# Decoder layer on one core: the sum of the two mix halves in self-attention moves from VectorE to GpSimd

## The chip, the cores and the metric

The kernel runs on one core of a Trainium2 chip, in one launch. The metric is the device time of that core in microseconds. The time before is a median of 1246.19 us over 3 runs (1243.86 to 1247.3).

## The reference, cut to what matters

One decoder layer over x of shape (16, 256, 128): self-attention, cross-attention to a context of 64 rows, and a feed-forward layer of 8 experts, each on a layernorm of x and added to x. The change lies in the self-attention:

```python
q = rmsnorm(rope(h @ w_qc @ w_qup), g_qnorm)        # 8 heads of 64
k = rmsnorm(rope(h @ w_k), g_knorm);  v = h @ w_v
kc, vc = mean of k, v over blocks of 32 positions
comp_out = softmax([q kc, sink]) vc                 # blocks that lie behind the query
sel_out  = softmax(q k, over the selected old blocks) v
sw_out   = softmax([q k, within a window of 64, sink]) v
g = sigmoid(q @ w_gate + b_gate);  g = g / max(sum(g), 1e-6)
mixed = g[0] * comp_out + g[1] * sel_out + g[2] * sw_out
x = x + (mixed in two groups @ w_out_group) @ w_out
```

The sum of the two middle results, each weighted per query and head, is the step that moves.

## The kernel before, in words

The program has three phases: self-attention over the 16 batch elements, cross-attention over them, then the experts. Each engine runs its own list of instructions, written out by hand in the order in which it is to run; semaphores are the only ties between the lists. No planner sets the order.

In the self-attention each batch element b is one round of eight heads (`h`, 0 to 7), and three elements are in work at once. While TensorE, ScalarE and VectorE do scores, exponentials and value products of element b, the tail of element b - 1 (normalising, mixing and projecting) and the front of b + 1 and b + 2 (layernorm, queries, keys, rope) are laid between its heads. The tail runs 17 times, with `b1` from 0 to 16: the first one, in round 0, works on an empty element, and the last one stands after the loop.

The mix is step `j == 3` of `dve_tail` (L1742 on), at head 3 of a round. `OT` holds, for four head pairs, the value products of the old blocks (columns 0 to 255) and of the window (columns 256 to 511), not yet normalised. TensorE spreads the weights of the queries into PSUM (`X` and `Y`, `pe_tail` j 3 and 3.5). VectorE multiplies `OT` by them, four products of 128x512 (L1745, counted by `cb_used`), and then adds the window's half to the old blocks' half, in place in `mixm` (L1748, 128 partitions of 4x256 f32, counted by `mix_ready`). TensorE's output projection (`pe_tail` j 5, L1803 and L1808) waits for `mix_ready` at head 7; VectorE adds its result to x (L1753) at the end of the round.

On VectorE these follow the sum at once: `kc` of `dve_front` (L1379 to L1383: `ks`, the sums over key blocks; `kc`, 8 elements, which adds the high and low parts; `kcg`), in rounds 0 to 14; then step `j == 0` of the tail (L1717 to L1720: `n`, `dx`); then `hTlo` (L1330), in rounds 0 to 13, which needs ScalarE's `hThi` (L1524). ScalarE makes the exponential of `dx` (L1760) before `hThi`, in that order. On TensorE, the V product (L1479) waits for the fourth of the mix's products, and the transposes of `hn` (L1438) wait for ScalarE's copy of V (L1543).

GpSimd has four things to do per round (`gpsimd`, L2050): `pool_rstd`, the reciprocal root for the layernorm of element b + 2; `pool_rope`, four products; and two `pool_norms`, powers of 16 and 2 elements. All of it reads and writes SBUF tiles. After its loop it makes masks and constants that the later phases wait for (`cross_masks`, `experts_consts`, counted by `consts_ready`).

Of the kernel before, what the change touches and what calls it, by code (L numbers as in the profile page):

```python
# [33 lines left out]
ALU = mybir.AluOpType  # L34
# [45 lines left out]
def bc(ap, axis, n):  # L80

    ap = ap.unsqueeze(axis)
    shape = list(ap.shape)
    shape[axis] = n
    return ap.broadcast_to(shape)
# [228 lines left out]
class Experts:  # L314
# [159 lines left out]
    def gpsimd(self, pool):  # L474
        k = self.k
        for t in range(self.NT):
            b = t % self.OBUF
            pool.wait_ge(self.o_ready, t + 1)
            for s in range(2):
                pool.indirect_dma_start(k.y_dram[:, :], bass.IndirectOffsetOnAxis(ap=self.idu[:, t % (2 * self.OBUF), s:s + 1], axis=0),  # L480
                                        self.ost[:, b, s, :], None, bounds_check=2 * self.N - 1, oob_is_err=False)\
                    .then_inc(self.sent[b], 16)
# [650 lines left out]
class SelfAttention:  # L1133
# [449 lines left out]
    def pool_norms(self, pool, n, ready, heads):  # L1583
        pool.wait_ge(ready.sem, ready.value(n, 1))
        half = self.k.minus_half[:, 0:2 * (heads.stop - heads.start)].rearrange("p (s h) -> p s h", s=2)
        pool.tensor_tensor(self.rq[:, :, heads], self.ms[:, :, heads], half, ALU.pow).then_inc(self.rq_ready.sem, 1)

    def pool_query_norms(self, pool, n):
        self.pool_norms(pool, n, self.msq_ready, slice(0, self.H))

# [114 lines left out]
    def dve_tail(self, dve, b1, par, j):  # L1705
        k, H, D = self.k, self.H, self.D
        st = self.tail_steps
        nm = self.nm[:, par].rearrange("p w s h -> p w (s h)")
        L = [self.LB[:, w * 256:(w + 1) * 256].rearrange("p (s j r) -> p s j r", s=2, r=32)[:, :, :, 0:2]
             .rearrange("p s j u -> p s u j") for w in range(2)]  # L1710
        sh = lambda t: t.rearrange("p (s u j) -> p s u j", s=2, u=2)
        if j == 0:
            st = self.dx_steps
            st.start(b1)


            dve.tensor_tensor(self.n12[:, 0, :], nm[:, self.OLD, :], nm[:, self.WIN, :], ALU.min)  # L1717
            st.done(dve.tensor_tensor(self.n12[:, 1, :], nm[:, self.WIN, :], nm[:, self.SINK, :], ALU.min))
            for a in range(2):
                last = dve.tensor_tensor(self.dx[:, 2 * a:2 * a + 2, :], bc(self.n12[:, a, :], 1, 2),  # L1720
                                         nm[:, a:a + 2, :], ALU.subtract)
            last.then_inc(self.dx_ready.sem, 1)
        if j == 2:
            st.start(b1)
            dve.wait_ge(self.ea_ready.sem, self.ea_ready.value(b1, 1))
            dve.wait_ge(self.L_ps.sem, self.L_ps.value(b1, 1))
            for i, (e, w) in enumerate(((0, self.OLD), (1, self.WIN), (2, self.WIN))):
                last = dve.tensor_tensor(sh(self.pl[:, i, :]), sh(self.ea[:, e, :]), L[w], ALU.mult)
            st.done(last)
            dve.tensor_tensor(self.LL[:, 0, :], self.pl[:, 0, :], self.pl[:, 1, :], ALU.add)  # L1730
            st.done(dve.tensor_tensor(self.LL[:, 1, :], self.pl[:, 2, :], self.ea[:, 3, :], ALU.add))
            st.done(dve.reciprocal(self.LL[:, :, :], self.LL[:, :, :]))
            st.done(dve.scalar_tensor_tensor(self.rr[:, :, :], self.LL[:, :, :], self.CS, self.gate[:, par, 1:3, :],
                                             ALU.mult, ALU.mult))
            dve.tensor_tensor(self.co[:, 0:2, :], self.ea[:, 0:2, :], bc(self.rr[:, 0, :], 1, 2), ALU.mult)
            st.done(dve.tensor_tensor(self.co[:, 2, :], self.ea[:, 2, :], self.rr[:, 1, :], ALU.mult))
            st.done(dve.tensor_tensor(self.co[:, 1, :], self.co[:, 1, :], self.co[:, 2, :], ALU.add))
            c = self.co[:, 0:2, :].rearrange("p w (s h) -> p s w h", s=2)
            hi, lo = (self.cs[:, :, 16 * a:16 * a + 16].rearrange("p s (w h) -> p s w h", w=2) for a in range(2))
            st.done(dve.tensor_copy(hi, c))  # L1740
            dve.tensor_tensor(lo, c, hi, ALU.subtract).then_inc(self.cs_ready.sem, 1)
        if j == 3:  # L1742
            for p in range(4):
                dve.wait_ge(self.cb_ps.sem, self.cb_ps.value(b1, p + 1))
                dve.tensor_tensor(self.mixm[:, p, :], self.OT[:, par, p, :], (self.X, self.Y)[p % 2], ALU.mult)\  # L1745
                    .then_inc(self.cb_used.sem, 1)
            dve.wait_ge(self.cb_used.sem, self.cb_used.value(b1, 4))
            dve.tensor_tensor(self.mixT, self.mixT, self.mixm[:, :, 256:512], ALU.add)\  # L1748
                .then_inc(self.mix_ready.sem, 1)
        if j == 6:  # L1750
            dve.wait_ge(self.y_ps.sem, self.y_ps.value(b1, 1))
            x = k.x_all[:, bass.ds(b1 * 2 + (k.tile0 - 2), 2), :]
            dve.tensor_tensor(x, x, self.X[:, 2 * P:].rearrange("p (s d) -> p s d", s=2), ALU.add)\  # L1753
                .then_inc(self.x_done.sem, 1)
# [295 lines left out]
    def gpsimd(self, pool):  # L2050
        pool.wait_ge(self.k.self_small, 16 * self.k.SELF_SMALL)
        self.pool_rope(pool, 0)
        self.pool_query_norms(pool, 0)
        self.pool_key_norms(pool, 0)
        self.k.self_pool_windows(pool)
        self.k.self_pool_select(pool)
        pool.memset(self.OT[:, :, :, :], 0.0)
        pool.memset(self.LT[:, :], 0.0).then_inc(self.k.consts_ready, 1)
        self.pool_rstd(pool, 1)
        self.pool_rope(pool, 1)  # L2060
        self.pool_query_norms(pool, 1)
        self.pool_key_norms(pool, 1)
        pool.wait_ge(self.k.cleared, 2)
        for b in range(0, self.k.B - 2):
            self.pool_rstd(pool, b + 2)
            self.pool_rope(pool, b + 2)
            self.pool_query_norms(pool, b + 2)
            self.pool_key_norms(pool, b + 2)
        self.k.cross_masks(pool)
        self.k.experts_consts(pool)  # L2070

# [523 lines left out]
```

## Time and profile before

| what | us |
|---|---|
| median of the runs | 1246.19 (1243.86 to 1247.3) |
| the profiled execution | 1246.47 |
| its span | 1244.6 |
| TensorE busy | 1036.7 (83%) |
| VectorE busy | 890.7 (72%) |
| ScalarE busy | 566.0 (45%) |
| GpSimd busy | 309.4 (25%) |
| L1748, the sum, 17 times | 1.224 each (median) |

The self-attention loop takes the first 45% of the span (its sum L1748 runs first at 86.2 us and last at 551.4). A busy share is an average over three phases with different limits, and says little on one of them; what sets the pace of the loop is to be read from its own stretch, in order of time. A time column of a timeline row is the start, the second the length, from the start of the first instruction to the end of the last where a row merges several.

### The profile page before, as it was taken

What the parts mean: (1) busy time and instruction counts of PE and PEld (TensorE: products, weight loads), DVE (VectorE), ACT (ScalarE), POOL (GpSimd) and SP (SyncE); (2) the same over time, 40 slices, a digit from 0 to 9 for tenths busy, and PEclk for the clock granted to TensorE, in tenths of its full rate; (3) what the DMA queues carried; (4) which work ended last, traced back from release to release, by engine and by line L of the source; (5) the groups of instructions that cost most, each with busy time, mean ns of one, the idle gap of its engine ahead of it and who ended that gap; (6) DMA issues with size and microseconds to landing.
All of it is one profiled execution on the core that took longest, in us unless ns stands there. A gap on an engine that the chain in (4) does not pass through costs nothing.

```text
span 1244.6 us, 34085 instructions
## 1 busy us (share of the span) xinstructions
PE 1036.7 (83%) x13538; PEld 745.9 (60%) x13538; DVE 890.7 (72%) x3218; ACT 566.0 (45%) x1285; POOL 309.4 (25%) x406
## 2 busy tenths in 40 slices
PE   2589999999999999876888888888788887299991
PEld 1367777777777777653555555555455554199991
DVE  5579999999999998654777777777777764234444
ACT  1245555555555555322555444444445453065550
POOL 6322122222122222000000303131312113345552
PEclk9989999999999999986988888888888887599996
DMA  4000000000000019990000000000000000122225
GB/s 120 1 2 10 2 10 2 11 2 11 2 10 11 2 36 230 206 176 5 2 2 1 19 2 19 1 19 2 19 4 17 8 13 17 41 69 81 76 62 202
DMA packets 61242, 47.47 MB, mean 38 GB/s; under 512 B 6317, under 2 KB 55376, under 8 KB 60576
## 3 DMA queue, kind: packets, MB, share of 16 engines
q1 hardware_dynamic: 56496, 36.71, 13.5%
q0 software_dynamic: 4592, 8.60, 2.1%
q8 instruction: 110, 1.80, 0.6%
q14 instruction: 44, 0.36, 0.1%
HBM read 17.57 MB, written 28.64 MB: 37 GB/s over the span
## 4 chain that ended last, share of the span: by engine, by line
DVE 52%; PE 36%; issue 4%; POOL 2%; ACT 2%; SPq 2%; DMA 2%; POOLq 0%; DVEq 0%; ACTq 0%
PE ps L380 6%; DVE x_mneg L779 4%; PE ps L769 4%; PE ps L687 4%; PE ps L850 4%; DVE x_mneg L778 3%; DVE a_mneg L1619 3%; DVE a_mixm L1745 3%; DVE a_mneg L1622 2%; PE ps L819 2%; PE ps L763 1%; DVE a_mixm L1748 1%; PE ps L368 1%; PE ps L369 1%; PE ps L370 1%
## 5 line engine op out<-in xcount | busy, mean ns | idle before, releaser
L839 ACT ACTIVATE x_E<-ps 128x512 f32<-128x512 f32 x256 | 152.5, 608 | 73.8 <-PE ps L819 71.5
L778 DVE TENSOR_REDUCE x_mneg<-ps 128x1 f32<-128x192 f32 x256 | 90.0, 352 | 101.0 <-PE ps L763 99.9
L769 PE MATMUL ps<-x_QM,x_KT 32*128 32x256 f16 (+2 forms) x768 | 108.1, 251 | 23.5 <-DVE x_QM L804 12.3
L779 DVE TENSOR_REDUCE x_mneg<-ps 128x1 f32<-128x320 f32 x256 | 122.7, 479 | 0.0
L769 PE MATMUL ps<-x_KT,x_QT 24*128 24x192 f16 (+1 forms) x512 | 109.0, 296 | 0.8 <-issue 0.8
L1672 ACT ACTIVATE a_E<-ps 128x512 f32<-128x512 f32 x128 | 77.9, 609 | 57.6 <-PE ps L1664 57.6
L769 PEld LDWEIGHTS ps<-x_QM,x_KT 32*128 32x128 f16 x768 | 55.0, 96 | 64.6 <-DVE x_QM L804 21.0
L480 POOL DMA_INDIRECT expert_rows<-f_ost,f_idu x78 | 76.7, 983 | 66.3 <-DVE f_ost L449 53.0
L1702 ACT COPY a_OT<-ps 128x448 f32<-128x448 f32 x65 | 34.6, 532 | 124.2 <-PE ps L1683 124.2
L1579 POOL TENSOR_TENSOR a_rope<-a_qraw,rope_sb 128x144 f32<-128x144 f32 x32 | 15.9, 497 | 297.0 <-ACT a_sq L1535 297.0
L1664 PE MATMUL ps<-a_QT,a_KT 128*128 128x64 f16 (+2 forms) x1280 | 80.1, 211 | 0.0
L850 PE MATMUL ps<-x_E,x_V 128*10 128x256 f32 (+2 forms) x1560 | 79.2, 342 | 0.8 <-ACT x_E L839 0.8
L819 PE MATMUL ps<-maskk_x,identB 128*128 128x64 bf16 (+1 forms) x768 | 78.0, 214 | 0.0
L763 PE MATMUL ps<-maskq_x,identB 128*128 128x128 bf16 x512 | 76.3, 235 | 0.0
L380 PE MATMUL ps<-W2f,f_h 128*128 x624 | 75.9, 275 | 0.0
L1683 PE MATMUL ps<-a_E,a_V 128*64 128x64 f32 (+2 forms) x1300 | 74.2, 262 | 0.1
L380 PEld LDWEIGHTS ps<-W2f,f_h 128*128 128x128 f32 x624 | 72.7, 192 | 0.4
L1110 POOL TENSOR_TENSOR x_rstd<-x_ve,minus_half 128x2 f32<-128x2 f32 x16 | 11.3, 705 | 247.6 <-DVE x_ve L628 247.6
L446 DVE TENSOR_TENSOR f_o<-ps,b_all 128x256 f32<-128x256 f32 x39 | 16.5, 424 | 72.6 <-issue 64.2
L309 POOL DMA_INDIRECT sorted_rows<-r_rows,r_posu x64 | 62.7, 979 | 20.7 <-issue 20.7
L1664 PEld LDWEIGHTS ps<-a_QT,a_KT 128*128 128x128 f16 x1280 | 67.8, 99 | 0.1
L411 ACT ACTIVATE f_h<-ps,b_sb 128x256 f32<-128x256 f32 x156 | 61.4, 475 | 5.8 <-PE ps L370 1.7
(363 smaller groups left out, 2746.9 us busy)
## 6 DMA issues: line engine op xcount, KB each, us to landing
sorted_rows<-pad_row SPq DMA_DIRECT2D x8, 2080.0 KB, 27.8
f_xs<-sorted_rows SPq DMA_DIRECT2D x39, 130.0 KB, 2.2
f_y<-expert_rows SPq DMA_DIRECT2D x4, 1024.0 KB, 6.1
ffn_raw<-in_L_ffn_W_dram SPq DMA_DIRECT2D x8, 256.0 KB, 2.7
out_dram<-f_y SPq DMA_DIRECT2D x8, 256.0 KB, 5.3
expert_rows<-f_ost,f_idu POOLq DMA_INDIRECT x78
sorted_rows<-r_rows,r_posu POOLq DMA_INDIRECT x64, 2.3
ctx_all<-in_ctx_dram SPq DMA_DIRECT2D x1, 512.0 KB, 6.6
```

The source lines that it names most:

```text
L380: last = pe.matmul(k.ps[:, 6 + g, s * P:(s + 1) * P], self.h32[:, g, c, s * P:(s + 1) * P], w2, start=(c == 0 and s == 0), stop=(c == self ...
L480: pool.indirect_dma_start(k.y_dram[:, :], bass.IndirectOffsetOnAxis(ap=self.idu[:, t % (2 * self.OBUF), s:s + 1], axis=0), self.ost[:, b, ...
L763: last = pe.matmul(self.s_bank(h)[:, at:at + P], self.k.identB[:, :], self.k.maskq_x[:, :], start=False, stop=True, skip_group_check=True)
L769: pe.matmul(out, weights, moving, start=start, stop=False, skip_group_check=True)
L778: dve.tensor_reduce(m[:, 0:1], S[:, 0:192], AX.X, ALU.max, negate=True)
L779: dve.tensor_reduce(m[:, 1:2], S[:, 192:512], AX.X, ALU.max, negate=True)\
L819: last = pe.matmul(self.t_bank(h)[:, at:at + n], self.k.identB[:, :], self.k.maskk_x[:, m:m + n], start=False, stop=True, skip_group_check ...
L839: act.activation(self.E32[:, u % 2, h % 4, :], self.t_bank(h), ACT.Exp).then_inc(self.exp_done.sem, 1)
L850: last = pe.matmul(self.o_bank(half)[32 * j:32 * j + self.VW, (u % 2) * 256 + q0:(u % 2 + 1) * 256], self.V32[:, par, c, 4 * u + j, :], se ...
L1664: last = pe.matmul(T[:, at:at + n], self.KT[:, par, part, k0:k0 + P], self.QT[:, par, h, q0:q0 + n], start=False, stop=(part == 0), skip_g ...
L1672: act.activation(self.E32[:, h, :], self.t_bank(h), ACT.Exp).then_inc(self.exp_done.sem, 1)
L1683: last = pe.matmul(self.O[D * j:D * j + D, w * 256 + q0:w * 256 + q0 + n], self.V32[:, par, o, :], self.E32[:, 2 * p + j, at:at + n], star ...
```

## The change

GpSimd does the sum of the two halves. It leaves step 3 of `dve_tail` and becomes `pool_mix`, which waits for the same four counts of `cb_used` and counts the same `mix_ready`. In GpSimd's loop it stands between `pool_rstd` and `pool_rope`; the loop now runs over all 16 rounds, with the older steps left out in the last two, and the seventeenth sum follows it, ahead of the masks and constants. Data, shapes and TensorE's and ScalarE's lists are the same.

```diff
+    def pool_mix(self, pool, b1):
+
+        pool.wait_ge(self.cb_used.sem, self.cb_used.value(b1, 4))
+        pool.tensor_tensor(self.mixT, self.mixT, self.mixm[:, :, 256:512], ALU.add).then_inc(self.mix_ready.sem, 1)
+
@@ dve_tail, j == 3
                 dve.tensor_tensor(self.mixm[:, p, :], self.OT[:, par, p, :], (self.X, self.Y)[p % 2], ALU.mult)\
                     .then_inc(self.cb_used.sem, 1)
-            dve.wait_ge(self.cb_used.sem, self.cb_used.value(b1, 4))
-            dve.tensor_tensor(self.mixT, self.mixT, self.mixm[:, :, 256:512], ALU.add)\
-                .then_inc(self.mix_ready.sem, 1)
@@ gpsimd
         pool.wait_ge(self.k.cleared, 2)
-        for b in range(0, self.k.B - 2):
-            self.pool_rstd(pool, b + 2)
-            self.pool_rope(pool, b + 2)
-            self.pool_query_norms(pool, b + 2)
-            self.pool_key_norms(pool, b + 2)
+        for b in range(self.k.B):
+            if b + 2 < self.k.B:
+                self.pool_rstd(pool, b + 2)
+            self.pool_mix(pool, b)
+            if b + 2 < self.k.B:
+                self.pool_rope(pool, b + 2)
+                self.pool_query_norms(pool, b + 2)
+                self.pool_key_norms(pool, b + 2)
+        self.pool_mix(pool, self.k.B)
         self.k.cross_masks(pool)
         self.k.experts_consts(pool)
```

VectorE's list at head 3 of a round, before; the second row is the four products, the third the sum:

```order
L1325 TENSOR_SCALAR a_hn<-x_all,a_mv,a_rstd 128x128 x2
L1745 TENSOR_TENSOR a_mixm<-a_OT,ps 128x512 x4
L1748 TENSOR_TENSOR a_mixm<-a_mixm 128x4x256
L1379 TENSOR_REDUCE a_ks<-a_KT 128x16
L1381 TENSOR_TENSOR a_kc<-a_ks 128x8
L1382 TENSOR_SCALAR a_kcg<-a_kc 128x8
L1383 SCALAR_TENSOR_TENSOR a_kcg<-a_kc,a_kcg 128x8
L1717 TENSOR_TENSOR a_n<-a_nm 128x16
L1718 TENSOR_TENSOR a_n<-a_nm 128x16
L1720 TENSOR_TENSOR a_dx<-a_n,a_nm 128x32 x2
L1330 TENSOR_TENSOR a_hTlo<-ps,a_hThi 128x256
```

The same place now (line numbers from `pool_norms` on are 2 to 6 higher in the changed file):

```order
L1325 TENSOR_SCALAR a_hn<-x_all,a_mv,a_rstd 128x128 x2
L1750 TENSOR_TENSOR a_mixm<-a_OT,ps 128x512 x4
L1379 TENSOR_REDUCE a_ks<-a_KT 128x16
L1381 TENSOR_TENSOR a_kc<-a_ks 128x8
L1382 TENSOR_SCALAR a_kcg<-a_kc 128x8
L1383 SCALAR_TENSOR_TENSOR a_kcg<-a_kc,a_kcg 128x8
L1722 TENSOR_TENSOR a_n<-a_nm 128x16
L1723 TENSOR_TENSOR a_n<-a_nm 128x16
L1725 TENSOR_TENSOR a_dx<-a_n,a_nm 128x32 x2
L1330 TENSOR_TENSOR a_hTlo<-ps,a_hThi 128x256
```

The sum is gone and `ks` stands right behind the products; nothing else moved.

GpSimd's list in the last round that has its older steps, and behind the loop, before:

```order
L1569 TENSOR_TENSOR a_rstd<-a_ve,minus_half 128x2
L1579 TENSOR_TENSOR a_rope<-a_qraw,rope_sb 128x9x16
L1580 TENSOR_TENSOR a_rope<-a_qraw,rope_sb 128x9x16
L1579 TENSOR_TENSOR a_rope<-a_qraw,rope_sb 128x9x16
L1580 TENSOR_TENSOR a_rope<-a_qraw,rope_sb 128x9x16
L1586 TENSOR_TENSOR a_rq<-a_ms,minus_half 128x2x8
L1586 TENSOR_TENSOR a_rq<-a_ms,minus_half 128x2
L2431 MEMSET maskq_x 128x128
```

The same place now:

```order
L1591 TENSOR_TENSOR a_mixm<-a_mixm 128x4x256
L1579 TENSOR_TENSOR a_rope<-a_qraw,rope_sb 128x9x16
L1580 TENSOR_TENSOR a_rope<-a_qraw,rope_sb 128x9x16
L1579 TENSOR_TENSOR a_rope<-a_qraw,rope_sb 128x9x16
L1580 TENSOR_TENSOR a_rope<-a_qraw,rope_sb 128x9x16
L1586 TENSOR_TENSOR a_rq<-a_ms,minus_half 128x2x8
L1586 TENSOR_TENSOR a_rq<-a_ms,minus_half 128x2
L1591 TENSOR_TENSOR a_mixm<-a_mixm 128x4x256 x3
L2437 MEMSET maskq_x 128x128
```

A sum stands ahead of the rope products of each round, and the three last sums (rounds 14, 15 and the one after the loop) stand ahead of the masks.

## Rows read from the trace of the kernel before

**Rows 1.** The page: the chain that ended last, by engine and by line.
```profile
DVE 52%; PE 36%; issue 4%; POOL 2%; ACT 2%; SPq 2%; DMA 2%; POOLq 0%; DVEq 0%; ACTq 0%
PE ps L380 6%; DVE x_mneg L779 4%; PE ps L769 4%; PE ps L687 4%; PE ps L850 4%; DVE x_mneg L778 3%; DVE a_mneg L1619 3%; DVE a_mixm L1745 3%; DVE a_mneg L1622 2%; PE ps L819 2%; PE ps L763 1%; DVE a_mixm L1748 1%; PE ps L368 1%; PE ps L369 1%; PE ps L370 1%
```

**Rows 2.** Busy time by stretch: stretch, us, engines, clock, DMA.
```profile
295.00:325.00 30.00, 28.87 (x447) 21.52 (x444) 27.35 (x91) 15.57 (x34) 6.18 (x7) 1.00 0.01 2
```

**Rows 3.** VectorE's timeline, one round: start, us, engine, line, operation, idle before.
```profile
292.89 2.47 DVE L1745 TENSOR_TENSOR a_mixm<-a_OT,ps 128x512 f32<-128x512 f32 x4
295.40 1.23 DVE L1748 TENSOR_TENSOR a_mixm<-a_mixm 128x1024 f32<-128x1024 f32 x1
296.54 0.68 DVE L1379 TENSOR_REDUCE a_ks<-a_KT 128x16 f32<-128x512 f16 x1
297.25 0.17 DVE L1381 TENSOR_TENSOR a_kc<-a_ks 128x8 f32<-128x8 f32 x1
...
298.03 0.29 DVE L1720 TENSOR_TENSOR a_dx<-a_n,a_nm 128x32 f32<-128x32 f32 x2
298.91 0.42 DVE L1330 TENSOR_TENSOR a_hTlo<-ps,a_hThi 128x256 f16<-128x256 f32 x1 [0.58 <-ACT a_hThi L1524]
```

**Rows 4.** The same round's timeline, TensorE and ScalarE.
```profile
295.42 0.20 PE L1479 MATMUL ps<-aKV_hi,a_hThi 128*128 128x64 f16 x1
...
297.38 0.34 ACT L1543 ACTIVATE a_V<-ps 128x192 f32<-128x192 f32 x1
...
297.82 0.44 PE L1438 MATMUL ps<-identF,a_hn 128*128 128x128 f32 x2
...
298.52 0.35 ACT L1524 CAST a_hThi<-ps 128x256 f16<-128x256 f32 x1
```

**Rows 5.** Timelines of VectorE and GpSimd at the powers of that round.
```profile
307.19 0.17 DVE L1341 TENSOR_SCALAR a_ms<-a_ms 128x16 f32<-128x16 f32 x1
...
307.67 0.82 DVE L1351 TENSOR_TENSOR a_rope<-a_qraw,rope_sb 128x288 f32<-128x288 f32 x2
...
307.45 3.55 POOL L1586 TENSOR_TENSOR a_rq<-a_ms,minus_half 128x16 f32<-128x16 f32 x2 [0.19 <-DVE a_ms L1341]
```

**Rows 6.** GpSimd's groups by line: shapes, count, busy us, mean ns, idle before.
```profile
L1579 POOL TENSOR_TENSOR a_rope<-a_qraw,rope_sb 128x144 f32<-128x144 f32 x32 | 15.9, 497 | 297.0 <-ACT a_sq L1535 297.0
L2167 POOL TENSOR_SCALAR_AFFINE_SELECT spread<-spread 128x1024 f16<-128x1024 f16 x2 | 2.3, 1150 | 0.1
L300 POOL TENSOR_TENSOR r_rows<-r_top,r_zr 128x8 f32<-128x8 f32 x8 | 1.7, 210 | 0.6
```

**Rows 7.** Timelines of VectorE and GpSimd in the setup, first `kc`.
```profile
37.61 0.69 DVE L1379 TENSOR_REDUCE a_ks<-a_KT 128x16 f32<-128x512 f16 x1 [2.66 <-ACT a_KT L1558]
38.33 0.57 DVE L1381 TENSOR_TENSOR a_kc<-a_ks 128x8 f32<-128x8 f32 x1
...
34.27 4.61 POOL L2147 TENSOR_SCALAR_AFFINE_SELECT select<-select 128x2048 f16<-128x2048 f16 x2
```

**Rows 8.** The timeline at head 4 and 5 of the last round.
```profile
533.91 1.22 DVE L1748 TENSOR_TENSOR a_mixm<-a_mixm 128x1024 f32<-128x1024 f32 x1
...
535.34 0.29 DVE L1720 TENSOR_TENSOR a_dx<-a_n,a_nm 128x32 f32<-128x32 f32 x2
...
535.82 0.58 ACT L1672 ACTIVATE a_E<-ps 128x512 f32<-128x512 f32 x1
...
536.75 0.10 PEld L1656 LDWEIGHTS ps<-maskk_a,identB 128*128 128x128 bf16 x1
```

**Rows 9.** The timeline after the loop, VectorE.
```profile
551.37 1.22 DVE L1748 TENSOR_TENSOR a_mixm<-a_mixm 128x1024 f32<-128x1024 f32 x1
...
556.99 0.42 DVE L1753 TENSOR_TENSOR x_all<-x_all,ps 128x256 f32<-128x256 f32 x1 [4.39 <-PE ps L1808]
557.45 0.48 DVE L622 BATCH_NORM_STATS2 x_stats<-x_all 128x6 f32<-128x128 f32 x2
```

**Rows 10.** GpSimd's timeline: the first and the last of the masks and constants.
```profile
490.17 0.20 POOL L2431 MEMSET maskq_x<- 128x128 bf16 x1
...
494.05 0.28 POOL L2147 TENSOR_SCALAR_AFFINE_SELECT upto<-upto 128x64 f32<-128x64 f32 x1
```

## The prediction

> **What bounds the kernel now.** I read the page's chain of waits first: VectorE holds 52% of it and TensorE 36%, GpSimd 2% [rows 1]. The table by stretch then says what the chain is like where the change sits. In a 30 us stretch of the self-attention loop VectorE is busy 27.35 us, TensorE 28.87, GpSimd 6.18, and the granted clock is 1.00, which is 2.4 GHz throughout [rows 2]. Both big engines look full, so the timeline has to tell which one sets the pace. On VectorE one round reads as an unbroken line: four products of the mix, the sum L1748 (1.23 us), then the key-block sums `ks`, `kc` and `kcg`, then `n` and `dx`, and only then a wait, 0.58 us, for ScalarE's `hThi` [rows 3]. That wait is not slack: ScalarE makes the exponential of `dx` just ahead of `hThi`, in its own order, so VectorE waits for the echo of its own `dx`. VectorE is the pace of rounds 0 to 12 or 13; everything that it does between two rounds is on the path.
>
> Call T the end of the fourth product, 292.89 + 2.47 = 295.36 in the round shown [rows 3]. Before the change `kc` ends at 297.25 + 0.17 = 297.42, which is T + 2.06.
>
> **What is removed.** Seventeen sums of 1.22 us on VectorE. The nearest reading would be 17 x 1.22 = 20.8 us gained. It isn't that, for two reasons worked out next: something else caps the gain, and the add, once on GpSimd, holds up the very instructions that move forward into its place.
>
> **The cap.** Even if the add vanished, `hTlo` cannot start with its operands missing. TensorE's V product starts at 295.42, when the fourth product has freed its bank; behind it stand the value products, ScalarE's copies, V at 297.38, and then the transposes of `hn` at 297.82 to 298.26; after them `hThi` could start at about 298.31 instead of 298.52 [rows 4]. None of these waits for the sum. So the most that a round can gain here is 0.21 us.
>
> **What is added.** One 128x1024 f32 sum on GpSimd, released by the same semaphore. GpSimd starts 0.09 us after a VectorE result (VectorE L1341 ends at 307.36, GpSimd L1586 starts at 307.45) [rows 5]. Its two-input rows: 128x8 takes 0.210 us and 128x144 takes 0.497 [rows 6]. That is 0.287 us for 136 elements, 2.11 ns each, so 0.21 + 1016 x 0.00211 = 2.35 us for 1024. No row shows the operation itself, so from both sides: the one-input 128x1024 select takes 1.15 us; the rope row scaled in proportion, 0.497 x 1024/144, gives 3.53 [rows 6]. I take 2.3, on the straight line through the two-input rows, and keep both ends.
>
> The Trainium skill has a time for this operation, on the page GPSIMD Engine Reference, section 3.1: 4497 ns on GpSimd against 2293 ns on VectorE for a 2048-element f32 add. Half of that is 2.25 us, an estimate from that page, and would take about 0.7 us off the sum below.
>
> **What it does to VectorE.** With the add gone, `ks` starts at once, and `kc` comes up at about T + 0.63, in the middle of GpSimd's add (T + 0.09 to T + 2.4). The trace has this meeting once, in the setup: `ks` (0.69 us) runs through GpSimd's select undisturbed, but the 8-element `kc` behind it takes 0.57 us instead of 0.17 and ends at 38.90, where the select ends at 38.88 [rows 3, 7]. So a small two-input sum on VectorE waits for the end of a GpSimd instruction that reads on. I take the same here: `kc` ends 0.02 us after the add, at T + 0.09 + 2.30 + 0.02 = T + 2.41, against T + 2.06 before. **That is 0.35 us later in each round, not 1.22 us earlier.** Everything behind it (`kcg`, `n`, `dx`, ScalarE's exponential, `hThi`, `hTlo`) moves by the same, because VectorE's line has no hole before `hTlo`.
>
> There is a row that speaks against it. During GpSimd's 3.55 us of powers, two of VectorE's two-input L1351, of 288 elements each, take 0.82 us together [rows 5], which leaves no room for a wait. Those powers have 16 and 2 elements, so they spend little of their time reading; the add reads nearly all the time, as the select does. I side with the setup's row.
>
> The Trainium skill, SBUF — State Buffer, section Who interferes with whom, says that a VectorE instruction with two SBUF inputs and a GpSimd instruction that reads SBUF exclude each other for the whole instruction, and that a reduction never contends. On `ks` and `kc` the setup agrees; on the powers the measured 0.82 us does not. By that rule the sum below stays as it is.
>
> **The sum,** against the profiled execution (1246.47 us, 1.87 around a span of 1244.6; the median of the runs is 1246.19, so 0.3 lower):
> - Rounds 0 to 13 have both `kc` and `hTlo`: 14 x 0.35 = 4.9 us. Round 14 has `kc` but no `hTlo`, and TensorE leads by then: nothing.
> - Round 15 has no `kc`; there `dx` meets the add. T is 533.87, the add would end near 536.26, `dx` near 536.4 instead of 535.63. ScalarE's exponential of `dx` stands before the score exponential that started at 535.82 and ends at 536.40; it would end near 537.2, and TensorE's next scores, at 536.75, wait for its bank [rows 8]: 0.5 us.
> - The tail: nothing covers the last sum. It ended at 551.37 + 1.22 = 552.59 [rows 9]; T is 551.34, GpSimd would end at 551.34 + 0.09 + 2.30 = 553.73: 1.1 us.
> - GpSimd's masks and constants for the later phases, done at 490.17 to 494.33 (4.16 us) [rows 10], now stand behind the last sum and end 4.2 us after it. VectorE asks for them when it starts `x_stats`, at 557.45, which is 4.9 us after the sum's end [rows 9]. Covered by 0.7 us: nothing; without that cover, at most the 4.2.
> - GpSimd's other work keeps its place: the reciprocal roots stand before the sum, the rope products and the powers come at the round's end (the powers at 307.45, [rows 5]), and GpSimd is idle between.
>
> 4.9 + 0.5 + 1.1 = 6.5, so 1246.47 + 6.5 = 1253.0 us. With the add at 2.2 us a round loses 0.25 and the sum is 4.9 us; at 2.5 it is 0.55 and 9.7. The break-even is an add of about 1.95 us.
>
> **Rivals.**
> 1. *No hold-up, not slower.* VectorE's short sums slip between GpSimd's reads, as L1351 does beside the powers, or the add is as short as the select. Then the cap decides: 14 x 0.21 = 2.9 gained. With the add at 2.3 the tail gives back 1.1 and the time is 1244.7; with 1.15 the tail is even and it is 1243.5. For it: [rows 5]. Against: [rows 7]. 13%.
> 2. *The cap is no cap, faster.* Were ScalarE's and TensorE's line ahead of `hThi` itself paced by VectorE, the 1.22 us would come through: 1246.5 - 14 x 1.22 + 1.1 = 1230.5. For it: the chain runs through L1748, 1% of the span [rows 1]. Against: nothing in [rows 4] waits for it. It also needs rival 1's free passage. 4%.
> 3. *The add is longer,* in proportion to the rope row, 3.53 us. A round loses 1.58: 22.1, the last round about 1.7, the tail 2.3: 1272.6. For it: GpSimd's per-element time is seen at 144 elements only. Against: 128x8 already takes 0.21, so most of a short row is fixed. 6%.
>
> **Chances.** The forecast has 77%, with its own range of 1249.5 to 1257.5 (the add between 2.15 and 2.55 us, and the spread of the runs shown, 1243.9 to 1247.3). To leave no more than two in ten outside I go a little below, 1247.5 to 1258. A change under 0.3%, 3.7 us, can't be told from none here. Slower by more: nearly all of the forecast's share and all of the third rival's, 79%. Within: the first rival and the forecast's lower edge, 16%. Faster: the second rival and a little of the first, 5%.
>
> **What would show it.** In the profile of the changed kernel: GpSimd's sum at 2.2 to 2.5 us, starting about 0.1 us after the fourth product; `kc` at about 1.8 us instead of 0.17, ending with the sum; `ks` unchanged at 0.68; the spacing of rounds up by 0.35 us; `dx` of the last round stretched; TensorE's L1803 at the tail released by GpSimd, 1.1 us later. If `kc` stays at 0.17, the hold-up is wrong and the time is near 1244; if `hTlo` then comes earlier by over a microsecond, the cap is wrong too.

## The result and the profile after

The changed kernel takes 1256.47 us, a median of 4 runs (1255.53 to 1259.77), against 1245.84 of the kernel before in the same rounds (4 runs, 1243.86 to 1247.3). The ratio is 1.01, with a 95% interval of 1.0087 to 1.0113. By the medians it is 10.6 us slower; 1253.0 was predicted. The two medians alone give a ratio of 1.0085, a little below that interval; against the larger sets of the kernel before that ran beside the experiments (medians 1245.3 and 1245.58) the difference is 11.2 and 10.9 us.

The profiled execution of the changed kernel is its longest, 1259.77 us with a span of 1258.1. Its three others are 3.2 to 4.2 us shorter, so not everything that differs between the two traces belongs to the change.

First the changed kernel's page: the chain that ended last, by engine and by line, and GpSimd's new group.

```profile
DVE 52%; PE 35%; issue 4%; POOL 2%; ACT 2%; SPq 2%; DMA 2%; POOLq 0%; DVEq 0%; ACTq 0%
PE ps L380 5%; DVE x_mneg L779 4%; PE ps L769 4%; PE ps L687 4%; PE ps L850 4%; DVE x_mneg L778 3%; DVE a_mneg L1624 3%; DVE a_mixm L1750 3%; DVE a_mneg L1627 2%; PE ps L819 2%; DVE a_kc L1381 2%; PE ps L763 1%; PE ps L368 1%; PE ps L370 1%; PE ps L369 1%
...
L1591 POOL TENSOR_TENSOR a_mixm<-a_mixm 128x1024 f32<-128x1024 f32 x17 | 40.2, 2362 | 200.0 <-DVE a_mixm L1750 200.0
```

Where the sum stood in the chain [rows 1], `kc`, a sum of 8 elements, now has 2% of the span. GpSimd's own share is no larger than before: what it costs is booked on VectorE.

The busy time of the stretch of [rows 2], now:

```profile
295.00:325.00 30.00, 28.26 (x434) 20.94 (x432) 27.42 (x89) 15.31 (x34) 8.56 (x8) 1.00 0.01 2
```

VectorE has lost an instruction of 1.22 us and is as busy as before, 27.42 against 27.35 us. A busy engine can be an engine that waits inside an instruction.

One round of the changed kernel in order of time, VectorE's line with GpSimd's and TensorE's rows among it (start, us, engine, line, operation, and the idle time before with its releaser); it answers to [rows 3 to 5]:

```profile
296.91 2.48 DVE L1750 TENSOR_TENSOR a_mixm<-a_OT,ps 128x512 f32<-128x512 f32 x4
299.30 0.68 DVE L1379 TENSOR_REDUCE a_ks<-a_KT 128x16 f32<-128x512 f16 x1
299.46 2.37 POOL L1591 TENSOR_TENSOR a_mixm<-a_mixm 128x1024 f32<-128x1024 f32 x1 [9.67 <-DVE a_mixm L1750]
300.01 1.84 DVE L1381 TENSOR_TENSOR a_kc<-a_ks 128x8 f32<-128x8 f32 x1
...
302.47 0.29 DVE L1725 TENSOR_TENSOR a_dx<-a_n,a_nm 128x32 f32<-128x32 f32 x2
...
303.35 0.42 DVE L1330 TENSOR_TENSOR a_hTlo<-ps,a_hThi 128x256 f16<-128x256 f32 x1 [0.58 <-ACT a_hThi L1524]
303.69 0.68 DVE L1624 TENSOR_REDUCE a_mneg<-ps 128x4 f32<-128x512 f32 x1
...
308.66 0.73 PE L1487 MATMUL ps<-a_QT,a_kcg 128*32 128x512 f16 x8
309.45 0.49 POOL L1579 TENSOR_TENSOR a_rope<-a_qraw,rope_sb 128x144 f32<-128x144 f32 x1 [7.62 <-ACT a_sq L1535]
309.61 0.36 DVE L1640 TENSOR_TENSOR a_nm<-a_mst 128x16 f32<-128x16 f16 x1
...
310.03 0.28 PE L1646 MATMUL ps<-ident,a_mst 128*128 128x128 f16 x2 [0.65 <-DVE a_nm L1640]
```

T, the end of the fourth product, is 296.91 + 2.48 = 299.39 here. The sum starts 0.07 us after T and ends at 301.83; `kc` begins 0.55 us into it and ends at 301.85. That is T + 2.46, against T + 2.06 before: 0.40 us late. `dx` (T + 3.08 against T + 2.67), `hTlo` (T + 3.96 against T + 3.55) and the maxima behind it carry the same 0.41 on.

Then comes a meeting that the prediction doesn't have. `nm`, the last of the short instructions that TensorE's transposes wait for, adds two halves of 16 elements and takes 0.36 us instead of 0.17. The first rope product starts just ahead of it, and the two end together, at 309.94 and 309.97. The same place of the kernel before, and the maxima of head 5 with TensorE's scores ahead of them:

```profile
298.90 0.30 PE L1612 MATMUL ps<-a_KT,a_QT 128*64 128x128 f16 x4
299.25 0.69 DVE L1619 TENSOR_REDUCE a_mneg<-ps 128x4 f32<-128x512 f32 x1
...
304.64 0.73 PE L1487 MATMUL ps<-a_QT,a_kcg 128*32 128x512 f16 x8
305.18 0.17 DVE L1635 TENSOR_TENSOR a_nm<-a_mst 128x16 f32<-128x16 f16 x1
305.41 0.28 PE L1641 MATMUL ps<-ident,a_mst 128*128 128x128 f16 x2
305.43 0.49 POOL L1579 TENSOR_TENSOR a_rope<-a_qraw,rope_sb 128x144 f32<-128x144 f32 x1 [19.64 <-ACT a_sq L1535]
```

There `nm` was done at 305.35, before the rope product began. Counted from T, the rope product stands at 10.07 before and 10.06 after: ScalarE's squares release it, and those follow TensorE's line. `nm` moved from 9.82 to 10.22, into it. TensorE's transposes wait for `nm`, so the 0.19 us is on the path. Before the change TensorE was done with its L1487 at 305.37 and `nm` at 305.35: the two engines reached this point together, as far as the profile can tell (the ends of matmuls are modelled). Now TensorE is done at 309.39, T + 10.0 as before, and then sits 0.65 us until `nm` is there; 0.04 us of that was there before. So what a round loses can be read at this one wait.

Over all rounds, the fourth products of rounds 0 and 13, before:

```profile
83.54 2.58 DVE L1745 TENSOR_TENSOR a_mixm<-a_OT,ps 128x512 f32<-128x512 f32 x4 [0.40 <-PE ps L1796]
...
472.12 2.47 DVE L1745 TENSOR_TENSOR a_mixm<-a_OT,ps 128x512 f32<-128x512 f32 x4
```

and after:

```profile
83.29 2.58 DVE L1750 TENSOR_TENSOR a_mixm<-a_OT,ps 128x512 f32<-128x512 f32 x4 [0.31 <-PE ps L1798]
...
479.79 2.48 DVE L1750 TENSOR_TENSOR a_mixm<-a_OT,ps 128x512 f32<-128x512 f32 x4
```

From the end of one to the end of the other, thirteen rounds take 474.59 - 86.12 = 388.47 before and 482.27 - 85.87 = 396.40 after. That is 7.93 us, **0.61 us a round** where 0.35 was predicted: 0.42 by the sum and 0.19 by the rope product.

The last round and the tail of the changed kernel, which answer to [rows 8 to 10]:

```profile
544.19 2.35 POOL L1591 TENSOR_TENSOR a_mixm<-a_mixm 128x1024 f32<-128x1024 f32 x1 [29.43 <-DVE a_mixm L1750]
544.32 2.38 DVE L1725 TENSOR_TENSOR a_dx<-a_n,a_nm 128x32 f32<-128x32 f32 x2
...
561.80 2.34 POOL L1591 TENSOR_TENSOR a_mixm<-a_mixm 128x1024 f32<-128x1024 f32 x1 [15.26 <-DVE a_mixm L1750]
564.29 1.19 PE L1805 MATMUL ps<-a_VW,a_pcT 128*128 128x256 f32 x2 [3.29 <-POOL a_mixm L1591]
566.67 0.28 POOL L2153 TENSOR_SCALAR_AFFINE_SELECT upto<-upto 128x64 f32<-128x64 f32 x1
569.39 0.48 DVE L622 BATCH_NORM_STATS2 x_stats<-x_all 128x6 f32<-128x128 f32 x2
```

`dx` of the last round is held to the sum's end, as forecast. In the tail TensorE now waits for GpSimd, and the masks and constants are done at 566.95, 2.4 us before `x_stats` starts.

The two spans differ by 13.5 us. From one fourth product to the next, the rounds up to 13 make 7.93 of it and the step to round 14 another 0.53. From there to the last round the time grows by 2.02, from there to the tail's last product by 0.15, from that to `x_stats` by 1.56, and the phases behind `x_stats` by 1.5; the changed kernel ends its first mix 0.25 us earlier. The run with the last sum on VectorE, below, tells most of what belongs to the change.

### The profile page after: what moved, and what is told of

The parts are those of the page before. It is cut to its first block, busy times and chain, and to the rows that moved or that the text cites. A ratio compares the mean times of both kernels' runs of the same rounds, so it can differ in the third digit from the quotient of the medians.

```text
span 1258.1 us, 34085 instructions
## 1 busy us (share of the span) xinstructions
PE 1042.5 (83%) x13538; PEld 749.9 (60%) x13538; DVE 899.3 (71%) x3201; ACT 566.2 (45%) x1285; POOL 347.7 (28%) x423
## 4 chain that ended last, share of the span: by engine, by line
DVE 52%; PE 35%; issue 4%; POOL 2%; ACT 2%; SPq 2%; DMA 2%; POOLq 0%; DVEq 0%; ACTq 0%
PE ps L380 5%; DVE x_mneg L779 4%; PE ps L769 4%; PE ps L687 4%; PE ps L850 4%; DVE x_mneg L778 3%; DVE a_mneg L1624 3%; DVE a_mixm L1750 3%; DVE a_mneg L1627 2%; PE ps L819 2%; DVE a_kc L1381 2%; PE ps L763 1%; PE ps L368 1%; PE ps L370 1%; PE ps L369 1%
## 5 line engine op out<-in xcount | busy, mean ns | idle before, releaser
L1591 POOL TENSOR_TENSOR a_mixm<-a_mixm 128x1024 f32<-128x1024 f32 x17 | 40.2, 2362 | 200.0 <-DVE a_mixm L1750 200.0
```

## The experiments

The theory: the sum's reads on GpSimd hold up VectorE's short two-input sums, first `kc`, and by the lateness that follows also `nm`. Its rivals: the sum is late in itself and something waits for it; what counts is that GpSimd is active at all; or the moved order on VectorE costs the time. A second question is whether the sum's 1.22 us on VectorE was on the path at all. Each edit is against the changed kernel unless it says otherwise. Times of the kernel before beside them are medians of 23 runs (1245.3) and, from the half sum on, of 27 (1245.58).

**The sum where nothing meets it.** GpSimd waits for `dx` before it adds; the seventeenth sum is VectorE's again.

```diff
 def pool_mix(self, pool, b1):
+    pool.wait_ge(self.dx_ready.sem, self.dx_ready.value(b1 + 1, 1))
     pool.wait_ge(self.cb_used.sem, self.cb_used.value(b1, 4))
```

> GpSimd's sum waits for dx as well, so it starts behind kc and n (about T + 1.5 us, T being the end of the fourth product of the mix) and runs beside hTlo, the maxima and nothing that has two SBUF inputs; the last sum is VectorE's again. Theory (the sum holds up VectorE's two-input instructions while it reads, and only those; what a freed VectorE can gain is capped by the line of TensorE and ScalarE in front of hThi): kc back to 0.17 us, the two stretched instructions gone, hTlo 0.2 us earlier in a round than in the kernel before; 14 x 0.21 = 2.9 us faster than before, near 1243. Rival A (no cap): 14 x 1.22 = 17 us faster, near 1229. Rival B (a GpSimd sum of this size slows VectorE wherever it stands): no faster than the changed kernel, 1253 to 1256.

Measured: 1244.97 us (11 runs), ratio to the kernel before 0.9996 (0.9987 to 1.0006). The timeline of a round, VectorE with GpSimd's sum:

```profile
294.08 0.17 DVE L1381 TENSOR_TENSOR a_kc<-a_ks 128x8 f32<-128x8 f32 x1
295.30 2.36 POOL L1592 TENSOR_TENSOR a_mixm<-a_mixm 128x1024 f32<-128x1024 f32 x1 [11.43 <-DVE a_dx L1726]
...
297.34 0.69 DVE L1625 TENSOR_REDUCE a_mneg<-ps 128x4 f32<-128x512 f32 x1
```

The same sum, as long as before and 1.8 us later, costs nothing, and `kc` is back at 0.17 us. So nobody waits for the sum itself in the rounds; it is the meeting that costs. The expected gain did not come: a round takes as long as before the change.

**The second meeting taken away.** The sum stays where the change put it; the rope products wait until `nm` is done.

```diff
+                pool.wait_ge(self.m_ready.sem, self.m_ready.value(b + 1, 1))
                 self.pool_rope(pool, b + 2)
```

> The changed kernel, but GpSimd's rope products wait for nm, the VectorE instruction that the changed kernel's profile shows at 0.36 us instead of 0.17 in a round. Theory (nm is held up by the first rope product, and that is 0.19 of the 0.61 us that a round lost): nm at 0.17, a round 0.19 us shorter, 14 x 0.19 = 2.7 us off the changed kernel, near 1253.8. Rival (the 0.19 only changes its place, because the later rope products now hold up VectorE's rope sum or something else): no difference to the changed kernel, 1256.5.

Measured: 1254.09 us (5 runs), ratio 1.0066 (1.0053 to 1.0079), 2.4 us below the changed kernel's median. The line `nm`, first of the changed kernel and then of this one (count, shortest, median and longest in ns):

```profile
L1640 DVE TENSOR_TENSOR a_nm<-a_mst x32: 174/177/366, 54.5 to 540.6; 128x16 f32<-128x16 f16 x32
```

```profile
L1640 DVE TENSOR_TENSOR a_nm<-a_mst x32: 174/176/176, 54.2 to 535.4; 128x16 f32<-128x16 f16 x32
```

No `nm` is long any more. Thirteen rounds take 394.08 us, 2.3 less than in the changed kernel; what is left over the kernel before, 5.6, is 0.43 a round, which is `kc` alone.

**No sum at all.** It is left out on both engines (the output lacks the window's half); `mix_ready` is counted after the fourth product. This shows all that leaving the sum out can bring.

```diff
+            dve.wait_ge(self.cb_used.sem, self.cb_used.value(b1, 4))
+            dve.sem_inc(self.mix_ready.sem, 1)
-            self.pool_mix(pool, b)
-        self.pool_mix(pool, self.k.B)
```

> The sum of the two halves is left out on both engines (the window's half is missing from the output); mix_ready is counted when the fourth product is done. It measures the cap by itself. Theory (cap): hTlo waits for the transposes of hn and comes 0.2 us earlier, VectorE sits idle a microsecond longer in front of it: 14 x 0.21 + 1.2 at the tail = 4.1 us faster than before, near 1241.7. Rival (no cap): 14 x 1.22 + 1.2 = 18 us faster, near 1227.5.

Measured: 1244.11 us (12 runs), ratio 0.9988 (0.9978 to 0.9999). The stretch of [rows 2] and a round's timeline without a sum, VectorE with TensorE's scores of head 5:

```profile
295.00:325.00 30.00, 28.85 (x448) 21.48 (x446) 26.27 (x91) 15.57 (x34) 6.19 (x7) 1.00 0.01 3
```

```profile
291.59 2.48 DVE L1750 TENSOR_TENSOR a_mixm<-a_OT,ps 128x512 f32<-128x512 f32 x4
...
297.40 0.42 DVE L1330 TENSOR_TENSOR a_hTlo<-ps,a_hThi 128x256 f16<-128x256 f32 x1 [1.39 <-ACT a_hThi L1524]
297.61 0.30 PE L1617 MATMUL ps<-a_KT,a_QT 128*64 128x128 f16 x4
297.95 0.69 DVE L1624 TENSOR_REDUCE a_mneg<-ps 128x4 f32<-128x512 f32 x1
```

VectorE has over a microsecond less to do in 30 us, and rounds take what they took: thirteen take 388.8 us against 388.5. T is 294.07, so `hTlo` stands at T + 3.33, 0.22 earlier than before, which is the gain that the prediction allowed as a cap. But the maxima behind it start at T + 3.88, as before (T + 3.89): they need TensorE's scores, which end at 297.91, T + 3.84, and did so before the change as well (298.90 + 0.30 = 299.20, T + 3.84). VectorE's line and TensorE's reach this point together, so nothing of the sum's 1.22 us was to be had in a round. Only the tail's own sum comes off: 5.30 us from the last product to `x_stats`, against 6.50 in the next run, where TensorE's last products take as long as here, 3.62 us. (In the profile of the kernel before, the same stretch is 6.11 us, with these products at 3.23.)

**The last sum back on VectorE.** Only the seventeenth sum, in the tail.

```diff
+            if b1 == k.B:
+                dve.wait_ge(self.cb_used.sem, self.cb_used.value(b1, 4))
+                dve.tensor_tensor(self.mixT, self.mixT, self.mixm[:, :, 256:512], ALU.add)\
+                    .then_inc(self.mix_ready.sem, 1)
-        self.pool_mix(pool, self.k.B)
```

> The changed kernel with the seventeenth sum, behind the loop, on VectorE as before; the masks and constants no longer stand behind it. Theory (the tail's sum is on the path, 2.4 us on GpSimd against 1.2): 1.2 to 1.6 us off the changed kernel, near 1255. Rival (the tail is covered, or the constants behind it are what is late): the same as the changed kernel, or with the constants on the path over 2 us off.

Measured: 1254.3 us (5 runs), ratio 1.0065 (1.0052 to 1.0078). The timeline of its tail, VectorE and TensorE:

```profile
557.83 1.23 DVE L1754 TENSOR_TENSOR a_mixm<-a_mixm 128x1024 f32<-128x1024 f32 x1
559.21 1.19 PE L1809 MATMUL ps<-a_VW,a_pcT 128*128 128x256 f32 x2 [2.13 <-DVE a_mixm L1754]
...
564.30 0.49 DVE L622 BATCH_NORM_STATS2 x_stats<-x_all 128x6 f32<-128x128 f32 x2
```

From the last product, at 557.80, to `x_stats` is 6.50 us instead of 7.67: 1.17, as the prediction's 1.1 for the tail. The other 0.39 of the 1.56 us is TensorE's, not the sum's: its last 16 products (L1810 in the changed kernel) take 3.62 us in these two profiles, at a granted clock of 0.50 (1.2 GHz), and 3.23 us in that of the kernel before, at 0.59. The medians put the gain at 2.2, with a spread of 2.5 us over these few runs. This profile also helps to sort the remaining differences. Its thirteen rounds take 396.4 us as well. From round 14 to the last round it takes 30.07 us (before 29.78, the profiled changed kernel 31.80). Most of what the profiled changed kernel has more there is no wait for a sum: at the start of round 15 TensorE sits 1.73 us, put down to issue, among its L1508, against 0.91 in the kernel before and 1.19 here, and behind that its granted clock, 1.00 (2.4 GHz) up to the sit, is 0.64 on average from 531.8 to 536.5 us, so that a product of 448 columns (L1610) takes 0.58 us instead of 0.35; in the kernel before and here it stays at 1.00. And after `x_stats` this kernel takes 689.0 us (before 687.15, the changed kernel 688.7, the sum-less kernel 687.8, the one with the late sum 688.6), so the phases that the change doesn't touch differ by as much as 1.8 us between profiles.

**Half of the sum.** GpSimd adds 128x512 instead of 128x1024 (the other half is left out); the last sum is whole and on VectorE.

```diff
-        pool.tensor_tensor(self.mixT, self.mixT, self.mixm[:, :, 256:512], ALU.add).then_inc(self.mix_ready.sem, 1)
+        pool.tensor_tensor(self.mixT[:, :, 0:128], self.mixT[:, :, 0:128], self.mixm[:, :, 256:384], ALU.add).then_inc(self.mix_ready.sem, 1)
```

> The changed kernel with a sum of half the width on GpSimd (128x512, released by the fourth product as in the changed kernel; the other half of each row is left out of the output) and the last sum, whole, on VectorE. Theory (kc waits for the end of the GpSimd sum, however long it is): the sum takes about 1.28 us, kc ends with it at T + 1.39 us, so it is stretched to about 0.75 us instead of 1.84, and it ends earlier than in the kernel before (T + 2.06), where TensorE's scores set the pace: no difference to the kernel before, 1245 (1243.5 to 1247). nm at 0.17. Rival (a fixed price of any GpSimd sum released at this point, by its start or by the semaphore): kc stays near 1.8 us and the time near 1254.

Measured: 1245.87 us (11 runs), ratio 1.0001 (0.9992 to 1.001). The timeline, VectorE with GpSimd's half sum:

```profile
291.88 0.68 DVE L1379 TENSOR_REDUCE a_ks<-a_KT 128x16 f32<-128x512 f16 x1
292.05 1.27 POOL L1591 TENSOR_TENSOR a_mixm<-a_mixm 128x512 f32<-128x512 f32 x1 [9.67 <-DVE a_mixm L1750]
292.60 0.74 DVE L1381 TENSOR_TENSOR a_kc<-a_ks 128x8 f32<-128x8 f32 x1
```

`kc` still ends with the add, 0.02 us after it, but now at about T + 1.4, earlier than the T + 2.06 of the kernel before. So the delay follows the add's length, and an end of `kc` no later than T + 2.06 costs nothing.

**A GpSimd instruction that reads nothing.** A memset of an unused tile stands in the sum's place (the sum is left out of the rounds).

```diff
+        self.scratch = sb("a_scratch", [P, 1400], BF16)
-        pool.tensor_tensor(self.mixT, self.mixT, self.mixm[:, :, 256:512], ALU.add).then_inc(self.mix_ready.sem, 1)
+        pool.memset(self.scratch[:, :], 0.0).then_inc(self.mix_ready.sem, 1)
```

> In place of the sum, which is left out in all rounds but the last, GpSimd only writes: a memset of 128x1400 bf16 into a tile of its own, released by the fourth product, about 1.2 us long, to T + 1.3. kc (two inputs in SBUF) comes up at T + 0.64 in its middle. Theory (kc is held up by GpSimd's reading): kc at 0.17 us; the small tensor_scalar kcg behind it may be the one that is held, to T + 1.3. Rival (any GpSimd instruction holds kc up): kc at 0.65 to 0.7 us, ending with the memset. The time, one run, should be that of the kernel before, within the spread.

Measured: 1246.58 us, one run. The timeline, GpSimd's memset and VectorE:

```profile
293.97 1.26 POOL L1592 MEMSET a_scratch<- 128x1400 bf16 x1 [9.64 <-DVE a_mixm L1751]
294.54 0.17 DVE L1382 TENSOR_TENSOR a_kc<-a_ks 128x8 f32<-128x8 f32 x1
294.74 0.52 DVE L1383 TENSOR_SCALAR a_kcg<-a_kc 128x8 f16<-128x8 f32 x1
```

The memset lasts from 293.97 to 295.23, and `kc` passes in its middle in 0.17 us, as all 16 times that it runs (166 to 168 ns). An active GpSimd is not enough to hold `kc`; what the memset lacks is the reading. Instead the one-input `kcg` behind it, 0.17 us in the kernel before and in the changed one, is held and ends 0.03 us after the memset. The trace of the kernel before has this case too: in its setup `kcg` (at 38.94) takes 3.89 us and ends at 42.83, 0.03 us after two memsets of GpSimd, one behind the other (L2057 and L2058, 38.83 to 42.80).

**The sum put into a better place.** If VectorE has room nowhere at T, perhaps it has elsewhere: GpSimd's sum starts after `hTlo`, and VectorE's first five gate instructions are moved between the tail's `dx` and `hTlo`, so that its wait for ScalarE is filled; the last sum is on VectorE.

```diff
 def pool_mix(self, pool, b1):
+        if b1 + 2 < self.k.B:
+            pool.wait_ge(self.hTlo_ready.sem, self.hTlo_ready.value(b1 + 2, 1))
+        else:
+            pool.wait_ge(self.gate_step.sem, self.gate_step.value(b1, self.gate_step.per))
@@ VectorE's list, at head 4 and 5
+                    self.dve_gates(dve, b, par, 0)
...
-                    self.dve_gates(dve, b, par)
+                    self.dve_gates(dve, b, par, 1)
```

> A version meant to use the time that VectorE was freed of: GpSimd's sum waits until hTlo is done (in the last two rounds until the gates are done), the last sum is VectorE's, and the first five instructions of the gates (1.35 us) move from behind the maxima of head 5 to the idle time in front of hTlo. Theory (a round gains only what lies ahead of VectorE's own late spots): the maxima of head 6 come 0.6 us earlier, TensorE's transposes behind them had only 0.34 us of idle time left, so a round gains 0.3 us, 14 x 0.34 = 4.8 us, near 1240.5. Rival A (TensorE's line is the pace over the whole round): the time of the kernel before, 1245. Rival B (the sum, now beside the gates' two-input products, holds VectorE up there by more than is gained): 1246 to 1250.

Measured: 1244.55 us (11 runs), ratio 0.9992 (0.9983 to 1.0001). Its timeline, GpSimd's sum, VectorE, and TensorE at the end of the head:

```profile
295.82 2.35 POOL L1597 TENSOR_TENSOR a_mixm<-a_mixm 128x1024 f32<-128x1024 f32 x1 [13.56 <-DVE a_hTlo L1330]
297.39 0.88 DVE L1427 TENSOR_TENSOR a_gate<-a_EX,a_gsum 128x48 f32<-128x48 f32 x1
299.01 0.69 DVE L1630 TENSOR_REDUCE a_mneg<-ps 128x4 f32<-128x512 f32 x1 [0.20 <-PE ps L1623]
...
301.11 0.18 DVE L1646 TENSOR_TENSOR a_nm<-a_mst 128x16 f32<-128x16 f16 x1
301.12 0.73 PE L1489 MATMUL ps<-a_QT,a_kcg 128*32 128x512 f16 x8
301.78 0.29 PE L1652 MATMUL ps<-ident,a_mst 128*128 128x128 f16 x2
```

The expected gain failed. VectorE is ahead now and waits for TensorE at the maxima; `nm` is done at 301.29, but TensorE's transposes come at 301.78, when its own L1489 is done. Thirteen rounds take 387.7 us against 388.5, 0.06 us a round and not the 0.3 expected. The sum found another victim, the gate product (0.88 instead of 0.24 us), which costs nothing there. The control, **the kernel before with the split gates alone**:

```diff
+                    self.dve_gates(dve, b, par, 0)
...
-                    self.dve_gates(dve, b, par)
+                    self.dve_gates(dve, b, par, 1)
```

> The kernel before, its sum on VectorE, with the gates split in the same way: the control for the version with the sum on GpSimd. Theory (VectorE has no idle time in front of hTlo when it does the sum itself): hTlo and the maxima of head 5 come about 1.3 us later, the same work stands in another order, and the time is that of the kernel before or a little more, 1245 to 1250. Rival (splitting the gates is itself what helps): the same gain as in the version with the sum on GpSimd.

Measured: 1244.97 us (10 runs), ratio 0.9996 (0.9987 to 1.0005). The maxima of head 5 come 0.69 us later than before the split (T + 4.58; 1.3 was expected) and the time is the same, so order alone does nothing either. No version stands clearly below the kernel before: with VectorE's work moved, reordered or left out, TensorE's line keeps the rounds where they were.

## Why the prediction was right and wrong

**The hold-up: right.** `kc` was to end 0.02 us after the add and did, in the whole sum and in the half; `ks`, a reduction, kept its 0.68 us. The late sum and the half sum bring the time back, so the cause is shown. The write-only run, beside the setup's select [rows 7], which reads and did hold `kc`, shows that it is GpSimd's reading. The row that spoke against it, the L1351 beside the powers [rows 5], remains true: the powers read as well and hold nothing. That this is because they spend little of their time reading is an argument that no run tested.

The Trainium skill, SBUF — State Buffer, section Who interferes with whom, has this rule, that a VectorE instruction with two SBUF inputs meets a GpSimd instruction that reads and not one that only writes. The add, the half add, the rope product and the memset here agree (1.84, 0.74, 0.36 and 0.17 us); the powers of [rows 5] do not.

**The add's length: right.** 2.36 us, taken as 2.30.

**The loss of a round: mis-sized, 0.61 us instead of 0.35, by one step that failed.** `kc`'s share is 0.42 and not 0.35, mostly because the add is 0.06 us longer. The other 0.19 is the step "GpSimd's other work keeps its place". It kept its place on the clock of TensorE and ScalarE, but VectorE did not keep its own: with 0.4 us of delay `nm` slid from 0.25 us ahead of the rope product's start to 0.16 us behind it. The prediction looked for what GpSimd's work would lose and not for what VectorE, once late, would run into. 14 rounds at 0.61 make 8.5 us instead of 4.9. The run with the rope products held back gives 2.4 us of it back by the medians, near the 0.19 x 14 = 2.7.

**The cap: right in kind, wrong in size.** It was put at 0.21 us at `hTlo`. That is what `hTlo` gains (0.22), but its own successor also waits for TensorE's scores, which gain nothing. The cap is 0. So "VectorE is the pace" was half of it: what VectorE loses behind T is lost, but TensorE's line ends at the same place, and nothing is won by relieving VectorE alone. This also takes what the first rival would have gained: the run with the late sum, free of any hold-up, is no faster than the kernel before.

**The tail: right; the last round: right in kind.** `dx` was held to the sum's end; the way through the last round grew by 0.15 us in the profile, less than the 0.5 put down, and in the forecast's total these 0.35 us hid a part of what the rounds lacked. The tail's sum costs 1.17 (1.1 predicted). The constants behind it are covered, by 2.4 us instead of 0.7, mostly since they take 2.9 us there and not 4.2.

**The sum made again:** 8.5 for the rounds, about 0.3 and 0.15 for the last two, 1.2 for the tail: 10.1. The 0.3 is uncertain, since the write-only run has it too. The medians differ by 10.6 and the interval of the ratio, times 1245.84, spans 10.8 to 14.1. What lies between 10.1 and these, from 0.5 to 4.0 us, is not attributed; TensorE's sit in round 15 with the clock behind it, and the later phases, differ by up to 2 us each between profiles.

## What to carry to other kernels

Before work is moved to GpSimd, look at what VectorE does during it: here every short sum or product of two SBUF tiles that came up during an add, a product or a select of GpSimd ended only when that ended, however small it was (during the powers none did), so the price is not the moved work but the place where it lands. A delay on one engine shifts it against all the others; go through every later overlap in the round with the delay added. And a cap is to be followed past the first instruction that could start earlier, to the point where the next engine's line comes in: here two lines ended within 0.05 us of each other, and taking 1.2 us off one of them brought nothing.

## What the runs showed of the hardware

- A GpSimd add of 128x1024 f32 took 2.36 us, one of 128x512 1.27, a rope product of 128x144 0.49: about 2.1 ns for each element and 0.2 us fixed.
- A GpSimd memset does not hold a two-input sum (0.17 us), but it holds the one-input `kcg`, f32 to f16, to its end: 0.52 us, the median of 16, instead of 0.17.
- The hold-up goes by what GpSimd's instruction has left: the same 8 elements took 1.84 us beside the whole sum, 0.74 beside the half and 0.17 beside none. VectorE's own work comes behind it: in the setup of the changed kernel, beside the selects, products of 256 and 512 elements took 2.00 and 2.48 us instead of 0.42 and 0.68, and ended 0.28 and 0.54 us after the select that held them.
- GpSimd's masks and constants took 2.9 us where VectorE waited, and 4.16 beside a busy VectorE [rows 10]; the first two selects alone 0.29 and 0.23 us against 0.79 and 0.74, beside VectorE's products of two SBUF tiles (L1361 and L1363).
- Left open: at the start of round 15 TensorE sits idle, put down to issue, ahead of the last four of its sixteen L1508: 0.91 us in the kernel before, 1.73 in the changed one, 1.58 with the rope products held back, 1.19 with the last sum on VectorE and in the write-only run, 0.85 with the half sum, 0.97 in the kernel before with split gates, 0.29 with the late sum and split gates, and none without a sum or with the late one alone. With one profile of each it is not shown whether the change has a part in it.
